# Softmax input and layer norms of a four-layer kernel: fill and maximum per head, two norms folded into the products around them

## The chip, the cores and the metric

One Trainium2 chip; the kernel runs on 8 of its cores at once, each core on one of the eight batch entries, with no exchange between them. The metric is the device time in microseconds of the slowest core. Engines: TensorE (PE, with its weight loads as PEld), VectorE (DVE), ScalarE (ACT), GpSimd (POOL) and SyncE (SP), which issues the transfers.

## The reference

Four layers in a row on `x` (8 x 128 x 256), with a context `ctx` (8 x 128 x 256). Layers 0 and 1 are a non-local block and a 16-head attention with instance norms; layer 3 is a recurrent (RWKV-like) block. The change lies in layer 2, a decoder block with self attention, cross attention and a feed-forward (S = 128 rows, 256 channels, 16 heads of 16):

```
def attention(q, k, v, mask):
    scores = einsum('bhqd,bhkd->bhqk', q, k) / sqrt(16)
    scores = scores * mask - 10000.0 * (1.0 - mask)
    return einsum('bhqk,bhkd->bhqd', softmax(scores), v)
x1  = h + attention(split(layernorm(h, ln1_s, ln1_b) @ w_qkv + b_qkv), ltor_mask) @ w_ao + b_ao
q   = layernorm(x1, ln2_s, ln2_b) @ w_q + b_q
x2  = x1 + attention(q, split(encoder @ w_kv + b_kv), cross_mask) @ w_co + b_co
out = x2 + gelu(layernorm(x2, ln3_s, ln3_b) @ w1 + b1) @ w2 + b2
```

All biases and norm scales are general (none is zero or one).

## The kernel before

Everything of one batch entry stays in SBUF. Each engine has one stream written out by hand, in order, and the streams meet through semaphores (`then_inc`, `wait_ge`); a wait holds all that stands behind it on its engine. TensorE's `keep_warm(n, bank)` are products of zeros that fill its gaps. The eight PSUM banks are handed on by the same semaphores.

Layer 1's attention (about 16 to 34 us) runs per head: TensorE scores, VectorE row maxima (L696), GpSimd splits the negated maxima of each pair of heads into two bf16 parts (L386, L387), TensorE puts them into the score product through the identity in bf16 (`maxima`, L1124), ScalarE exponentials. GpSimd casts the identity to bf16 (L378) right ahead of the first split.

Layer 2, the order of work for one attention `a` (0 self, 1 cross):
- `ln(i, x, ...)` on VectorE: statistics (L773, L775), ScalarE square root (L525), reciprocal (L777), normalised rows `XH` (L778); TensorE transposes both halves (`turn_ln`, L1216); ScalarE scales and shifts half 0 to `LNT` (L533), VectorE half 1 (L782).
- TensorE projects queries (`of_queries`, L1229), keys and, late, values; VectorE and ScalarE evict the queries twice each, once per parity of the head, with the bias (`QT`, L788, L540).
- Scores of four heads at a time (t = 0..3, L1263). VectorE masks a block of four heads (`masked`, L797, one 128x512 instruction), VectorE (blocks 0 and 3, L803) or GpSimd (blocks 1 and 2, L412) adds the fill, and VectorE takes the four negated row maxima (`maxima`, L809). ScalarE runs one exponential per head (L550) with its row sum.
- TensorE turns the probabilities (L1306), VectorE copies them out (`PT2`, L827, L847, half a block on ScalarE), TensorE forms the context (L1281), the reciprocal sums are spread, turned (L1287) and multiplied in (L833), and the output product adds onto the residual in one bank (L1320).

Then `ln(1)` or `ln(2)` starts from that bank. After the second attention come the feed-forward's two products (L1339, L1345) with eight gelus on ScalarE between (L570), the copies of two columns of the encoder states (L883) and layer 3's first norm. While the second attention runs, GpSimd multiplies layer 3's mixing weights (L431, L432).

## Time and profile before

| | |
|---|---|
| time, median of 3 runs (lowest to highest) | 121.06 us (120.81 to 121.53) |
| the profiled execution: its time | 121.91 us |
| its span, slowest core; all cores | 120.1 us; 118.2 to 120.1 |
| busy of the span: PE, DVE, ACT, POOL | 88%, 63%, 55%, 23% |
| granted TensorE clock | 1.000 on all cores |

The span runs from the first to the last instruction of the slowest core; the time holds some 1.8 us more around it. PE's busy share holds the products of zeros. Shares are means over stages with different limits, so they say little on one stage. The trace rows below are from this one execution, on that core, in microseconds from the span's start unless marked ns.

### The profile page before, as it was taken

To read this page: it belongs to the slowest core of one execution; us is meant where nothing else is said; L and a number is where in the kernel's file an instruction comes from. 1 tells how busy PE (TensorE), PEld (TensorE's weight loads), DVE (VectorE), ACT (ScalarE), POOL (GpSimd) and SP (SyncE) were. 2 spreads that over 40 slices of the span, in tenths; PEclk is the share of its full clock that TensorE was granted. 3 is DMA by queue.
4 is the path that set the end of the run, shared out by engine and by line. 5 is a ranking of instruction groups with operands and counts; after the bars stand their busy time and mean duration, and the time that the engine had idled before them with its cause. 6 is when DMAs were issued, how large, how long until landed. Compare 5 with 4: busy or idle time off the path is not lost.

```text
span 120.1 us, 2479 instructions; the slowest of 8 cores (118.2 to 120.1 us)
## 1 busy us (share of the span) xinstructions
PE 106.0 (88%) x941; PEld 74.3 (62%) x941; DVE 75.6 (63%) x204; ACT 65.8 (55%) x184; POOL 27.2 (23%) x53
## 2 busy tenths in 40 slices
PE   6949787999999798979889879899899999998790
PEld 4726444555348676555666546698677999575480
DVE  4047757998256749995659975400629599953732
ACT  2202355897767172996474986576635733231560
POOL 4010204332870502600005920000005419100000
PEclk9999999999999999999999999999999999999999
DMA  2266789999997310000000000000000000000001
GB/s 88 36 178 126 181 276 309 326 289 284 352 327 289 120 53 0 0 0 5 0 0 0 0 5 0 0 0 0 0 5 3 0 5 5 0 0 0 0 0 44
DMA packets 4094, 9.93 MB, mean 83 GB/s; under 512 B 1041, under 2 KB 2674, under 8 KB 3698
## 3 DMA queue, kind: packets, MB, share of 16 engines
q1 hardware_dynamic: 4072, 9.77, 26.4%
q8 instruction: 7, 0.11, 0.4%
q14 instruction: 5, 0.04, 0.1%
q10 hardware_dynamic: 10, 0.00, 0.0%
HBM read 9.64 MB, written 0.13 MB: 81 GB/s over the span
## 4 chain that ended last, share of the span: by engine, by line
PE 52%; ACT 15%; DVE 13%; DMA 11%; SPq 4%; issue 3%; POOL 0%; DVEq 0%
DMA IDENT<-in_masks_dram 11%; ACT AREA L550 10%; PE PS L1022 5%; PE PS L1138 4%; PE PS L1152 4%; PE PS L1339 3%; PE PS L1386 3%; PE PS L1345 3%; DVE AREA L797 2%; PE PS L1010 2%; PE PS L1320 2%; DVE XH L778 2%; PE PS L1229 2%; DVE BST L773 2%; PE PS L1380 2%
## 5 line engine op out<-in xcount | busy, mean ns | idle before, releaser
L1022 PE MATMUL PS<-FILLER 128*128 128x256 bf16 x237 | 34.6, 282 | 1.2 <-POOL FILLER L369 0.9
L1022 PEld LDWEIGHTS PS<-FILLER 128*128 128x128 bf16 x237 | 22.2, 101 | 8.2 <-issue 2.3
L550 ACT ACTIVATE AREA<-AREA,NMX 128x128 f32<-128x128 f32 x32 | 12.3, 388 | 4.1 <-DVE NMX L809 4.1
L696 DVE TENSOR_REDUCE NMX<-PS 128x2 f32<-128x512 f32 x16 | 10.3, 683 | 1.6 <-PE PS L1110 1.5
L503 ACT ACTIVATE AREA<-PS 128x512 f32<-128x512 f32 x16 | 9.0, 596 | 2.3 <-PE PS L1138 2.0
L412 POOL TENSOR_TENSOR AREA<-AREA,FILL 128x512 f32<-128x512 f32 x4 | 5.0, 1273 | 20.2 <-DVE AREA L797 20.2
L1306 PE MATMUL PS<-IDENT,AREA 128*128 128x128 f32 x32 | 5.2, 285 | 1.5 <-ACT AREA L550 0.7
L437 POOL TENSOR_TENSOR WORK<-WORK,SX 128x256 f32<-128x256 f32 x2 | 1.4, 724 | 21.4 <-ACT WORK L585 21.4
L797 DVE SCALAR_TENSOR_TENSOR AREA<-PS,MASKS 128x512 f32<-128x512 f32 x8 | 5.5, 686 | 1.0 <-PE PS L1263 0.9
L550 ACT ACTIVATION_READ_ACCUMULATOR AREA<-AREA,NMX 128x1 f32 x32 | 6.0, 187 | 0.0
L809 DVE TENSOR_REDUCE NMX<-AREA 128x4 f32<-128x512 f32 x8 | 5.5, 684 | 0.5 <-POOL AREA L412 0.5
L1138 PE MATMUL PS<-QS,KS 64*128 64x256 bf16 x32 | 5.5, 272 | 0.2 <-ACT QS L497 0.2
L1306 PEld LDWEIGHTS PS<-IDENT,AREA 128*128 128x128 f32 x32 | 3.4, 140 | 3.6 <-ACT AREA L550 2.2
L1110 PE MATMUL PS<-KS,QS 64*128 64x256 bf16 x32 | 5.0, 271 | 0.3 <-ACT QS L489 0.2
L533 ACT ACTIVATE LNX<-PS,col 128x128 f32<-128x128 f32 x5 | 2.3, 455 | 5.3 <-PE PS L1216 5.3
L883 DVE COPY LNX<-ENC 128x2 f32<-128x2 f32 x2 | 0.2, 166 | 7.4 <-PE PS L1345 7.4
L1152 PE MATMUL PS<-AREA,VV 128*32 128x256 f32 x64 | 4.9, 390 | 0.0
L921 DVE TENSOR_TENSOR_SCAN AREA<-WORK,PS 128x512 f32<-128x512 f32 (+1 forms) x5 | 4.8, 990 | 0.0
L1263 PE MATMUL PS<-KT,QT 32*128 32x128 f32 x64 | 4.0, 320 | 0.7 <-DVE AREA L797 0.6
L477 ACT ACTIVATE KS<-PS,col 128x512 bf16<-128x512 f32 x3 | 2.0, 690 | 4.1 <-PE PS L1037 4.1
L1138 PEld LDWEIGHTS PS<-QS,KS 64*128 64x128 bf16 x32 | 1.8, 94 | 3.7 <-ACT AREA L503 1.8
L1216 PE MATMUL PS<-IDENT,XH 128*128 128x128 f32 x10 | 2.2, 300 | 2.1 <-DVE XH L778 2.1
(276 smaller groups left out, 230.2 us busy)
## 6 DMA issues: line engine op xcount, KB each, us to landing
W<-in_w_ff_dram SPq DMA_DIRECT2D x2, 1024.0 KB, 12.4
W<-in_w_dram SPq DMA_DIRECT2D x1, 2048.0 KB, 15.3
WH<-in_wh_dram SPq DMA_DIRECT2D x2, 768.0 KB, 16.3
SEL<-in_sel_dram SPq DMA_DIRECT2D x1, 704.0 KB, 15.5
row<-in_rows_dram SPq DMA_DIRECT2D x1, 640.0 KB, 17.9
WO<-in_wo_dram SPq DMA_DIRECT2D x1, 512.0 KB, 15.7
BITS<-in_bits_dram SPq DMA_DIRECT2D x2, 192.0 KB
fst<-in_first_dram SPq DMA_DIRECT2D x1, 256.0 KB, 3.0
```

Source lines behind the costliest of these rows:

```text
L412: g.tensor_tensor(SM[:, a, hs, :], SM[:, a, hs, :], FILL[:, a, :].unsqueeze(1).to_broadcast([P, 4, C]), ALU.add).then_inc(sc_filled, 1)
L503: s.activation(PT[:, h, :, :], pair(3 + h % 2), ACT.Exp, scale=float(D1) ** -0.5).then_inc(t_exp, 1)
L550: last = s.activation(SM[:, a, h, :], SM[:, a, h, :], ACT.Exp, bias=NMX2[:, a, h:h + 1], accum_out=RS2[:, a, n:n + 1])
L696: v.tensor_reduce(NMX[:, :, h], pair(h % 3), AX.X, ALU.max, negate=True).then_inc(s_max, 1)
L797: v.scalar_tensor_tensor(out=SM[:, a, 4 * k:4 * k + 4, :], in0=PS[:, SCORES_AT[k][0]:SCORES_AT[k][0] + G, SCORES_AT[k][1]:SCORES_AT[k][1] ...
L809: v.tensor_reduce(NMX2[:, a, 4 * k:4 * k + 4], SM[:, a, 4 * k:4 * k + 4, :], AX.X, ALU.max, negate=True).then_inc(sc_nmax, 1)
L921: v.tensor_tensor_scan(columns(ST3), WS[:, e, 0:n, :].rearrange("p j c -> p (j c)"), kv, 0.0, ALU.mult, ALU.add).then_inc(st_ready, 1)
L1022: mm(pair(bank)[:, 0, :].rearrange("p (r n) -> p r n", r=2), FILLER[:, :], FILLER[:, :].unsqueeze(1).to_broadcast([P, 2, P]), start=True, ...
L1110: last = mm(PS[:, h % 3, q * N:(q + 1) * N], QS[r:r + ROWS1, m, q * 128:(q + 1) * 128], KS[r:r + ROWS1, m, :], start=True, stop=True)
L1138: last = mm(PS[:, 3 + h % 2, k * N:(k + 1) * N], KS[r:r + ROWS1, m, k * 128:(k + 1) * 128], QS[r:r + ROWS1, m, :], start=True, stop=True)
L1152: last = mm(PS[32 * i:32 * i + 32, 6 + j % 2, (j // 2) * N:(j // 2 + 1) * N], VV[:, k, VC * h:VC * h + 32], PT[:, h, k, :], start=(k == 0) ...
L1306: last = tr(PS[:, bank, g * C:(g + 1) * C], SM[:, a, 4 * k + g, :], IDENT[:, :])
```

## The change

Layer 2 is rewritten in these parts:
- **Fill and maximum per head.** GpSimd's fills and VectorE's four-head fills and maxima go. Per head one `tensor_tensor_reduce` adds the fill, negates and takes the minimum into `NMX2`; each exponential waits for its own head (and uses `scale=-1.0`).
- **Evictions placed anew.** VectorE evicts both parities of a query block at once; of the turned probabilities VectorE copies blocks 0, 1 and 3, ScalarE block 2; both turned sums go to ScalarE; the values of self attention go through ScalarE's `VE` and GpSimd.
- **Norms 1 and 2 folded** (the second and the third of the layer). The output weights and the residual are centred ahead (ScalarE sums their columns or biases, GpSimd subtracts), and TensorE forms the centred result already turned in two banks (`after_context_turned`), beside the plain one. ScalarE and VectorE only scale it by the norm's weight. The deviation is applied later: for the cross attention as the mask step's scalar, for the feed-forward by VectorE to the first product's result (`U`, with a row of deviations made by TensorE). The norm's shift becomes biases: `LQ`, added to the queries by a product with a diagonal of deviations, and `FB` for the gelu.
- **The feed-forward's bias product** `ln3_b @ w1` in two batches of four blocks (`ff_bias`), one ahead of the first norm, one ahead of the last scores of cross attention.
- Some fillers are dropped or set anew, some semaphores merged (the masks, the second rows and the output weights share `mid_in`; `W1` has its own `w1_in`), and the copies of the encoder's columns move ahead of the feed-forward's end.

```diff
 # gpsimd, behind IDENT_B
+            for a, name in enumerate(("bq_self", "bq_cross")):
+                o = COLS[name][0]
+                g.tensor_tensor(BQS[:, 2 * a:2 * a + 2], col[:, o:o + 4:2], col[:, o + 1:o + 4:2], ALU.add).then_inc(bqs_ready, 1)
+            pool.wait_ge(bqs_ready, 2)
+            for e in range(2):
+                last = g.tensor_scalar(DBQ[:, e, :], IDENT[:, :], BQS[:, 2 + e:3 + e], None, ALU.mult)
+            last.then_inc(dbq_ready, 1)
...
-            pool.wait_ge(fill_ready, 1)
-            fills(0)
-            fills(1)
+            def residual_centred(a, to, x):
+                g.tensor_scalar(to, x[:, :], BMV[:, a, 0:1], MB[:, a:a + 1], ALU.subtract, ALU.add).then_inc(centred_ready, 1)
+            def wo_centred(a):
+                pool.wait_ge(row_means, a + 2)
+                for c in range(2):
+                    last = g.tensor_scalar(WOC[:, a, c, :], WO[:, a, c, :], WOM[:, a, c:c + 1], None, ALU.add)
+                last.then_inc(centred_ready, 1)
...
+            residual_centred(0, X2BC, X2B)
+            wo_centred(0)
+            pool.wait_ge(ve_ready, 2)
+            values(0, "bv_self")
+            wo_centred(1)
+            pool.wait_ge(res_copied, 1)
+            g.tensor_tensor(X3B[:, :], XN[:, :], rv("b_co"), ALU.add).then_inc(res_ready, 1)
+            pool.wait_ge(res_ready, 1)
+            residual_centred(1, X3BC, X3B)
 # scalar
+            for i, name in enumerate(("b_ao", "b_co")):
+                last = s.activation(JUNK[:, i, :], rv(name), ACT.Copy, scale=-1.0 / N, accum_out=MB[:, i:i + 1])
...
+            def ln_folded(i, name):
+                act.wait_ge(ln_tr, LN_TR[i][0])
+                s.activation(LNT[:, i, 0, :], PS[:, XT_BANK[0], 0:C], ACT.Copy, scale=cv(name)).then_inc(ln_act, 1)
+                ln_scale(i)
+                if i == 1:
+                    s.activation(XN[:, :], PS[:, AO_BANK, 0:N], ACT.Copy).then_inc(res_copied, 1)
+            def column_sum(a, c):
+                last = s.activation(JUNK[:, 2 + 2 * a + c, :], WO[:, a, c, :], ACT.Copy, scale=-1.0 / N, accum_out=WOM[:, a, c:c + 1])
...
-                for k in range(4):
-                    act.wait_ge(sc_nmax, 4 * a + k + 1)
-                    for h in range(4 * k, 4 * k + 4):
+                for h in range(H2):
+                    act.wait_ge(sc_nmax, H2 * a + h + 1)
...
+                act.wait_ge(p_tr, 5 * a + 3)
+                s.activation(PT2[:, a, 8:12, :], quarter(PT_BANK[2]), ACT.Copy).then_inc(p_out_act, 1)
 # vector
+            def ln_folded(i, x, name, scaled):
+                step(v.bn_stats(BST[:, i, :], x))
+                v.bn_aggr(BMV[:, i, :], BST[:, i, :]).then_inc(ln_var, 1)
+                dve.wait_ge(ln_tr, LN_TR[i][1])
+                v.tensor_scalar(LNT[:, i, 1, :], PS[:, XT_BANK[1], 0:C], cv(name, 1), None, ALU.mult).then_inc(ln_dve, 1)
+                dve.wait_ge(ln_std, i + 1)
...
+                    v.tensor_scalar(DIAG[:, i - 1, :], IDENT[:, :], VEP[:, i:i + 1], None, ALU.mult).then_inc(ln_hat, 1)
...
+                    for h in range(G * k, G * k + G):
+                        v.tensor_tensor_reduce(SM[:, a, h, :], SM[:, a, h, :], FILL[:, a, :], -1.0, -LOWEST, ALU.add, ALU.min,
+                                               NMX2[:, a, h:h + 1]).then_inc(sc_nmax, 1)
+                for k in range(4):
+                    masked(k)
+                    filled(k)
...
+            for j in range(FF // N):
+                dve.wait_ge(ff_mm, j + 1)
+                v.tensor_tensor(U[:, 2 * j:2 * j + 2, :], half(4 + j, 0), RSDB[:, :].unsqueeze(1).to_broadcast([P, 2, C]),
+                                ALU.mult).then_inc(ff_scaled, 1)
 # tensor
+            def ff_bias(n):
+                bank, at = FB_AT[n]
+                for i, o in enumerate(FB_OF[n]):
+                    for c in range(2):
+                        last = mm(PS[:, bank, at + i * FB_N:at + (i + 1) * FB_N], W1[:, c, o * P:(o + 1) * P],
+                                  cv("ln3_b", c).to_broadcast([P, FB_N]), start=(c == 0), stop=(c == 1))
...
-                keep_warm((20, 14, 14, 14, 14)[i], 5)
+                if i == 0:
...
+                    pe.wait_ge(w1_in, 16)
+                    ff_bias(0)
+                keep_warm((0, 14, 14, 14, 14)[i], 5)
...
+                def query_bias(e):
+                    mm(PS[:, 4 + e, 0:C], block_of(LQ, e), DIAG[:, 0, :], start=False, stop=True).then_inc(qe_mm, 1)
...
+                pe.wait_ge(ct_ready, 2 * a + 2)
+                after_context(1).then_inc(ao_mm, 1)
+                after_context_turned(0, 1).then_inc(ln_tr, 1)
+                after_context_turned(1, 0)
+                last = after_context_turned(1, 1)
+                last.then_inc(ln_tr, 1)
...
             attention(0)
-            turn_ln(1)
             attention(1)
-            turn_ln(2)
```

## Rows read from the trace of the kernel before

**Rows 1.** The cores: span and mean granted clock, the slowest core.

```profile
core 1: 120.1 us, clock 1.000
```

**Rows 2.** The chain that ended last, layer 2: start, duration, engine, tile, line.

```profile
45.08 0.70 DVE AREA L797
...
47.87 6.28 ACT AREA L550 x32
...
54.84 0.57 PE PS L1281 x16
55.42 0.26 PE PS L1287
...
57.25 0.43 DVE BST L773
...
62.06 0.70 DVE AREA L797
...
74.23 0.43 DVE BST L773
...
77.18 3.69 PE PS L1339 x32
80.87 3.47 PE PS L1345 x16
84.36 0.24 DVE LNX L883 x2
```

**Rows 3.** VectorE's timeline, pairs of independent instructions: start, duration of the pair.

```profile
51.84 0.48 DVE L733 TENSOR_TENSOR V<-PS,row 128x128 f32<-128x128 f32 x2
...
90.24 0.61 DVE L891 SCALAR_TENSOR_TENSOR WORK<-PS,col,SX 128x128 f32<-128x128 f32 x2 [2.30 <-PE PS L1364]
```

**Rows 4.** Groups by line and shape: busy us, mean ns of one, idle before.

```profile
L827 DVE COPY AREA<-PS 128x512 f32<-128x512 f32 x6 | 3.9, 680 | 0.0
L921 DVE TENSOR_TENSOR_SCAN AREA<-WORK,PS 128x512 f32<-128x512 f32 x3 | 3.5, 1205 | 0.0
L431 POOL TENSOR_SCALAR QS<-MW,col 128x160 f32<-128x160 f32 x2 | 1.4, 686 | 0.0
L921 DVE TENSOR_TENSOR_SCAN AREA<-WORK,PS 128x256 f32<-128x256 f32 x2 | 1.3, 668 | 0.0
L423 POOL TENSOR_TENSOR V<-VE,row 128x128 f32<-128x128 f32 x2 | 0.9, 462 | 0.0
L878 DVE SCALAR_TENSOR_TENSOR X0S<-SX,col,LNX 128x128 f32<-128x128 f32 x2 | 0.6, 350 | 0.0
L754 DVE TENSOR_TENSOR EX<-EX,SQ 128x128 f32<-128x128 f32 x2 | 0.6, 286 | 0.2 <-ACT SQ L509 0.2
```

**Rows 5.** ScalarE's timeline around the first norm, with the idle time ahead of each.

```profile
40.62 0.29 ACT L525 ACTIVATE VEP<-BMV,eps 128x1 f32<-128x1 f32 x1 [1.41 <-DVE BMV L775]
42.30 0.46 ACT L533 ACTIVATE LNX<-PS,col 128x128 f32<-128x128 f32 x1 [1.38 <-PE PS L1216]
42.77 1.28 ACT L537 ACT_TABLE_LOAD   x1
```

**Rows 6.** The issue of W1, and the landing times of the feed-forward's two weights.

```profile
15.56 1.05 SPq L347 DMA_DIRECT2D W<-in_w_ff_dram  x1
...
W<-in_w_ff_dram SPq DMA_DIRECT2D x2, 1024.0 KB, 12.4
```

**Rows 7.** Timeline of GpSimd and TensorE where layer 1's exponentials begin.

```profile
19.27 0.29 POOL L378 CAST IDENT_B<-IDENT 128x128 bf16<-128x128 f32 x1 [5.93 <-DMA IDENT<-in_masks_dram]
...
19.92 0.20 POOL L386 CAST NMP<-NMX 128x4 bf16<-128x4 f32 x1 [0.37 <-DVE NMX L696]
...
21.17 0.28 PE L1124 MATMUL PS<-QS,IDENT_B 128*128 128x256 bf16 x1
```

**Rows 8.** Timeline of VectorE and GpSimd in layer 3, with and without overlap.

```profile
90.89 0.43 DVE L896 TENSOR_TENSOR WORK<-WORK,LNX 128x256 f32<-128x256 f32 x1
...
92.84 0.72 POOL L437 TENSOR_TENSOR WORK<-WORK,SX 128x256 f32<-128x256 f32 x1
92.84 1.00 DVE L896 TENSOR_TENSOR WORK<-WORK,LNX 128x256 f32<-128x256 f32 x1
```

More of the change, by code:

```diff
@@ L61 @@
 STACK_BANK = ((2, 3, 4, 5), (0, 1, 6, 7))
-LATE = 10
+LATE = 9
+FIRST_MM = {name: i + 1 for i, name in enumerate(("pg", "k", "mt", "th", "at", "y", "v", "q"))}
 FIRST_ACT = dict(mt=1, th=2, at=3)
+FOLDED_MM = dict(query_bias=1, ff_bias=(2, 3), deviations=4)
+FB_OF = ((0, 1, 2, 3), (4, 5, 6, 7))
+FB_AT = ((0, 0), (2, N))
+FB_N = 64
+LN_TR = (1, (2, 3), (4, 5), 6, 7)
+CENTRED = dict(residual_self=1, wo_self=2, wo_cross=3, residual_cross=4)
 COLS = {}
@@ L404, in _, with values @@
             g.tensor_tensor(XN[:, :], XN[:, :], MF[:, :], ALU.mult).then_inc(xn_ready, 1)
-            def fills(a):
-                for k in POOL_FILLS:
-                    pool.wait_ge(sc_masked, 4 * a + k + 1)
-                    hs = slice(4 * k, 4 * k + 4)
-                    g.tensor_tensor(SM[:, a, hs, :], SM[:, a, hs, :], FILL[:, a, :].unsqueeze(1).to_broadcast([P, 4, C]),
-                                    ALU.add).then_inc(sc_filled, 1)
-            pool.wait_ge(rows_b_in, 16)
+            def values(a, bias):
+                for par in range(2):
+                    pair_of = lambda x: x.rearrange("p (h r d) -> p h r d", r=2, d=D2)[:, :, par, :]
+                    to = V2[:, a, :, par * D2:(par + 1) * D2].rearrange("p (h r) d -> p h r d", r=2)[:, :, par, :]
+                    last = g.tensor_tensor(to, pair_of(VE[:, :]), pair_of(rv(bias)), ALU.add)
+                last.then_inc(v2_ready, 1)
+            pool.wait_ge(mid_in, 48)
             pool.wait_ge(x2_ready, 1)
@@ L723, in _ @@
             sums_out(1)
[L725 removed]
+            dve.wait_ge(mid_in, 48)
             v.tensor_scalar(FILL[:, :, :], MASKS[:, :, :], -1.0, 10000.0, ALU.add, ALU.mult).then_inc(fill_ready, 1)
[L728 to L734 removed]
             sums_out(2)
@@ new lines, in attention, with queries @@
+            def attention(a):
+                def queries(e):
+                    dve.wait_ge(qe_mm, 2 * a + e + 1)
+                    o = COLS["parity"][0]
+                    parity = col[:, o:o + 2].unsqueeze(2).to_broadcast([P, 2, C])
+                    src = PS[:, 4 + e, 0:C].unsqueeze(1).to_broadcast([P, 2, C])
+                    if a == 1:
+                        v.tensor_tensor(QT[:, a, 2 * e:2 * e + 2, :], src, parity, ALU.mult).then_inc(qt_dve, 1)
+                        return
+                    v.scalar_tensor_tensor(out=QT[:, a, 2 * e:2 * e + 2, :], in0=src, scalar=BQS[:, 2 * a + e:2 * a + e + 1], in1=parity,
+                                           op0=ALU.add, op1=ALU.mult).then_inc(qt_dve, 1)
+                if a == 0:
+                    dve.wait_ge(bqs_ready, 1)
+                    dve.wait_ge(fill_ready, 1)
+                queries(0)
+                if a == 0:
+                    dve.wait_ge(ke_mm, 2)
+                    v.tensor_scalar(KT[:, 0, 0, :], half(6, 0)[:, 0, :], cv("bk_self"), None, ALU.add).then_inc(kt_dve, 1)
+                queries(1)
@@ new lines, in attention @@
+                turned(0, range(G), 1)
+                turned(1, range(G), 2)
+                keep_warm(5, 7)
+                pe.wait_ge(sc_masked, 4 * a + 4)
+                pe.wait_ge(*((biased, 1) if a == 0 else (res_ready, 1)))
+                mm(PS[:, AO_BANK, 0:N], IDENT[:, :], (X2B, X3B)[a][:, :], start=True, stop=False)
+                pe.wait_ge(centred_ready, CENTRED[("residual_self", "residual_cross")[a]])
+                mm(PS[:, XT_BANK[0], 0:C], block_of((X2BC, X3BC)[a], 0), IDENT[:, :], start=True, stop=False)
@@ L1312, in attention @@
+                turned(2, range(G), 3)
+                turned(3, (0, 1), 4)
+                context(0)
+                mm(PS[:, XT_BANK[1], 0:C], block_of((X2BC, X3BC)[a], 1), IDENT[:, :], start=True, stop=False)
+                turned(3, (2, 3), 5)
+                pe.wait_ge(rr_ready, 2 * a + 1)
+                pe.wait_ge(p_out, 3 * a + 2)
+                sums_turned(0)
                 context(1).then_inc(cx_mm, 1)
```

356 lines of the change are left out of this document (193 added, 163 removed).

## The prediction

> **What bounds the kernel now.** I read the cores first: the slowest ends at 120.1 us, with the full clock [rows 1]. Then the chain that ended last, in order of time, for where the two attentions and the feed-forward sit on it [rows 2]. The reader is to see one pattern twice, 17.0 us apart. From the first masking (45.08) to the last exponential (47.87 + 6.28 = 54.15) it is 9.07 us: VectorE masks, fills and takes maxima for 2.79, then ScalarE runs sixteen exponentials, 0.39 each. From there to the statistics of the next norm (57.25) it is 3.10 us of transposes, context and output product; from these to the next masking (62.06) 4.81 us, a chain of small steps through three engines: statistics, square root, reciprocal, normalising, transposes, scaling, query product. After the second attention the statistics start at 74.23 and the feed-forward's second product ends at 84.34: 10.11 us, of which 7.16 are two unbroken runs of TensorE. So ScalarE's exponentials are the pace inside an attention and latency between; a gain must come from starting the exponentials earlier or from a shorter chain between. Last I read the timelines of VectorE and GpSimd, for what the moved work meets.
>
> **Fill and maximum.** Per block of four heads there is now one masking (0.70) and four instructions that each add the fill to one head and reduce it. The fused instruction is nowhere in the trace. Two independent two-input instructions of its shape take 0.48 together, 0.286 alone, so 0.20 apart; two scalar-tensor-tensor ones, which do two operations like it, take 0.61 together, so 0.26 to 0.27 apart [rows 3, 4]. I take 0.25, near the second, as it has two operations but no scalar from a tile; ends 0.21 and 0.39 (below). A block is then 0.72 + 4 x 0.25 = 1.72 us of VectorE against 4 x 0.39 = 1.56 of ScalarE: VectorE becomes the pace. The last block's first maximum comes 3 x 1.72 + 0.72 + 0.25 = 6.13 after the first masking; a hand-over and four exponentials add 1.67: 7.80 instead of 9.07. Two attentions: -2.54. Each further 0.01 costs about 0.3 us over both; at 0.21 ScalarE is still the pace.
>
> **The tail of an attention.** VectorE's last maximum now comes 0.92 before the last exponential ends; before, it was through at 51.84 against 54.15 [rows 2, 3]. Behind it on VectorE wait a copy (0.68 [rows 4]), a reciprocal and its spread (some 0.45) and a second copy. Only then, 1.0 after the last exponential, can TensorE turn the first sums (0.26), run two context blocks (0.57), turn the second sums (0.26) and run the last block (0.43 with its end): 2.5. A context multiply with its hand-over (0.35) and the output product (0.75) make it 3.60, where 3.06 were taken to that product's end [rows 2]. The third copy and both sums' evictions, now on ScalarE, lie beside this. Two attentions: +1.08.
>
> **Second layer norm.** Normalising, transposes and their waits leave the path: TensorE builds the centred residual already turned, in four more calls of two passes behind the output product. From that product's end: the first turned half is there after 0.2; ScalarE's table load (1.28 and a first use of 0.20 [rows 5]) starts behind its last eviction, 1.1 before, and ends at 0.38; scaling 0.38. VectorE's statistics and its half end at 1.07; with the hand-over the query product starts at 1.17. By 0.11 a pass (3.69 / 32 [rows 2]) it takes 0.44 per half and the rank-one bias 0.22 per half; three fillers take 0.32, scores and hand-over 0.56: 3.37 instead of 4.85. Gain 1.48. The square root and its diagonal (until 1.34) lie beside the first half's product; the copy of the residual and GpSimd's centring too, needed only later in that attention. That VectorE now evicts all four query blocks, 0.45 per pair, falls into its wait for scores.
>
> **Third layer norm and feed-forward.** 1.17 as above, first product 3.65, the row of deviations 0.22, the residual 0.43, second product 3.47, its end 0.16: 9.10 instead of 10.14 from the output product. Gain 1.04. VectorE's scalings (0.43 each, as for any 256 columns [rows 8]) follow each pair of products within 0.6 us and the gelus run in time: the last is needed 2.6 us after the second product starts. The copies of the encoder's columns, 0.24 ahead of the next statistics [rows 2], move under it: 0.20.
>
> **Work ahead of the first norm.** ScalarE's two bias means (about 0.49 each: 0.39 for 128 columns with a sum, some 0.1 for 128 more) fit in its 1.41 us of idleness; three column sums behind the square root (1.47) meet 1.38, so up to 0.1 is lost; without the cover all five are 2.45 [rows 5]. TensorE's bias products (1.3, and sixteen passes of 64 columns, 0.05 to 0.11 each) stand where twenty fillers stood in front of a wait: 0 to 0.1. I take 0 for both. W1, issued at 15.56, took some 12.4, so its wait at 39 is free; the three transfers of the merged wait are issued ahead of it [rows 6]. The second bias batch sits in front of the last scores of cross attention: 1.8 us at most, in a gap of about 2.2.
>
> **GpSimd, first stall.** Two sums and two scalings of the identity now stand between the cast of the identity and the splitting of the second pair's maxima. On the slowest core that cast runs at 19.27, when the identity lands; the split follows at 19.92, and TensorE comes to use it at 21.17 [rows 7]. The new work is 2 x 0.20 and 2 x 0.55 (0.686 for 160 columns, scaled to 128 [rows 4]): the split starts at 21.15 and, with its second step, is done at 21.65: +0.50, on a stretch where TensorE has no gap behind. Bounds: 0 where the identity lands early, 0.9.
>
> **GpSimd, second stall.** The fused instruction reads two tiles in SBUF. A two-input VectorE instruction of 256 columns took 0.43 alone and 1.00 when a GpSimd one of 0.72 started with it [rows 8]: it stood still. In self attention the values (2 x 0.46) and the centring of the second output weights (2 x about 1.0) now run from about 47.5, amid the fills; in cross attention the four products of the mixing weights (about 0.5 to 0.7 each) do [rows 4]. If VectorE stands still for each of them, less what passes under maskings, which read one tile in SBUF, that is 2.30 and 1.45; if GpSimd is the one that waits, 0. I take half, +1.90, as either may come first. The Trainium skill, SBUF — State Buffer, "Who interferes with whom", calls this port pair an exclusive lock, for which the loser waits in full; the 1.00 against 0.43 agrees, and by the rule the term would lie nearer 3.75.
>
> **Sum:** -2.54 + 1.08 - 1.48 - 1.04 - 0.20 + 0.50 + 1.90 = -1.78 us. The profiled execution took 121.91 (span 120.1 and 1.8 around it), 0.85 above the median of the runs; it would take 120.1, the median 121.06 - 1.78 = 119.3.
>
> **Rivals.**
> *The fused instruction is cheap and the ports matter little.* At 0.21 per head the terms before the two stalls sum to -5.4; with half the port stall 118.0, with none 116.1. For it: the 0.20 of two-input instructions. Against: two operations and a result per row. 0.20.
> *It runs at half rate (ends slower).* An instruction that carries a value from element to element exists in this trace: the scan takes 1.205 for 512 columns and 0.668 for 256 [rows 4], 2.1 ns per column more. An add costs (0.43 - 0.286) / 128 = 1.1 [rows 4, 8]; doubling adds 0.13 to 0.14 and gives 0.34 to 0.39 per head. Then the fill takes 9.0 to 9.6 and gains nothing, and the terms before the stalls sum to -1.3 or more: 122.2 and up. The time is no longer below that of now from 0.31 per head on. Against: a scalar-tensor-tensor with both inputs in SBUF took 0.350 [rows 4], and two with one in PSUM 0.61 together [rows 3], so the inputs alone don't halve it. 0.20. The Trainium skill, Vector Engine (DVE) Microarchitecture Reference, "Points that are easy to get wrong", says that such instructions with two sources in SBUF that aren't bf16 run at half throughput, as no port is left for the accumulator; the 0.350 is of one without an accumulator, and no run here shows one with it.
> *The ports lock in full.* 3.75 instead of 1.90: 121.1, no change. 0.18.
> *The folded norms give nothing*, because the table load, late by 1.3 more, holds the turned halves in both norms and eats their 2.5: 121.8. Against: it starts 1.1 ahead of the product's end by my sum. 0.05.
> The forecast has 0.37.
>
> **Chances and range.** A difference under 0.5% (0.6 us) can't be told from none here. Alone the forecast spans 118.1 to 120.5 (0.34 of its 0.37 faster, 0.03 the same). With the rivals: faster 0.34 + 0.20 + 0.02 = 0.56; the same 0.03 + 0.10 + 0.02 + 0.01 = 0.16; slower 0.06 + 0.18 + 0.04 = 0.28 (lock, half rate, norms, in this order). The range 116.7 to 122.6 leaves out the cheapest end of the first rival and the dearest of the second, about 0.1 each.
>
> **What would show it.** Per-head instructions on VectorE 0.25 apart, more beside GpSimd. First masking to last exponential 7.8 to 9.5. From the output product's end to the next masking 3.4, to the end of the feed-forward's second product 9.1. The split on GpSimd at 21.2 on a core whose identity lands after 19. It is wrong if the per-head spacing passes 0.31, or if the scaling of the turned halves waits for ScalarE's table.

## The result, and the profile after

| | before | after |
|---|---|---|
| median of four runs, us | 121.03 (120.81 to 121.53) | 117.94 (117.79 to 118.06) |
| ratio, 95% interval | | 0.9738 (0.9706 to 0.9771) |
| profiled execution, us | 121.91 | 117.90 |

The changed kernel is 3.1 us faster. That is inside the range of the prediction and on its side, but the forecast had 1.8: its two terms for GpSimd were far too dear. The median lies just below the 118.1 to 120.5 that the forecast spans alone, in the part of the range that the prediction gave to its first rival. Times and ratios, here and below, are of executions in the faster of the program's two states.

The cores come first, as in [rows 1]:

```profile
core 1: 114.1 us, clock 0.999
...
core 3: 115.9 us, clock 1.000
```

The slowest differs from the fastest by 1.8 us, and all of it lies ahead of the first norm: its input `X2` is ready between 37.34 and 39.13 us, by core. From there to the first statistics of layer 3 every core takes 41.15 to 41.17 us, and in the kernel before 44.58 to 44.68. This stretch is therefore the finest measure here, and the stages below are cut from it. A stage ends where an instruction of VectorE starts or ScalarE's last exponential ends (by its own start and length: 0.10 earlier than the end of the chain's row in [rows 2], which holds the read of its row sum too). Medians of the eight cores, us:

```
stage                                      before   after   forecast of the change
X2 ready -> first masking                    5.18    5.21    0
self: first masking -> last exponential      8.97    8.04   -1.27 and its share of the stall
      -> statistics of norm 2                3.21    3.57   +0.54
      -> first masking of cross attention    4.80    3.57   -1.48
cross: first masking -> last exponential     8.96    7.94   -1.27 and its share of the stall
      -> statistics of norm 3                3.21    3.74   +0.54
      -> statistics of layer 3              10.28    9.08   -1.24
sum                                         44.61   41.16
layer 3's statistics -> end                 35.61   35.62
```

VectorE's timeline of the changed kernel on core 3, self attention (start, duration, line, operation, tiles), answers to the masking in [rows 2] and to the pairs of [rows 3]. Line 903 is the masking, line 912 the fused instruction, line 921 a copy in the tail, line 941 the last reciprocal.

```profile
44.34 0.69 DVE L903 SCALAR_TENSOR_TENSOR AREA<-PS,MASKS 128x512 f32<-128x512 f32 x1 [0.17 <-PE PS L1401]
45.07 0.29 DVE L912 CUSTOM_DVE_ANT_0 AREA<-AREA,FILL 128x128 f32<-128x128 f32 x1
45.28 0.08 DVE L912 DVE_READ_ACCUMULATOR2_ANT NMX<- 128x1 f32 x1
45.28 0.28 DVE L912 CUSTOM_DVE_ANT_0 AREA<-AREA,FILL 128x128 f32<-128x128 f32 x1
...
45.92 0.68 DVE L903 SCALAR_TENSOR_TENSOR AREA<-PS,MASKS 128x512 f32<-128x512 f32 x1
...
47.07 0.54 DVE L912 CUSTOM_DVE_ANT_0 AREA<-AREA,FILL 128x128 f32<-128x128 f32 x1
...
47.54 0.54 DVE L912 CUSTOM_DVE_ANT_0 AREA<-AREA,FILL 128x128 f32<-128x128 f32 x1
...
48.01 0.68 DVE L903 SCALAR_TENSOR_TENSOR AREA<-PS,MASKS 128x512 f32<-128x512 f32 x1
...
49.16 0.47 DVE L912 CUSTOM_DVE_ANT_0 AREA<-AREA,FILL 128x128 f32<-128x128 f32 x1
...
51.34 0.68 DVE L921 COPY AREA<-PS 128x512 f32<-128x512 f32 x1
...
52.92 0.19 DVE L941 RECIPROCAL RR<-RS 128x8 f32<-128x8 f32 x1
...
55.95 0.43 DVE L866 BATCH_NORM_STATS2 BST<-PS 128x6 f32<-128x256 f32 x1 [0.89 <-PE PS L1459]
...
56.62 0.35 DVE L870 TENSOR_SCALAR LNX<-PS,col 128x128 f32<-128x128 f32 x1
```

The fused instruction of a head is called a head below. Heads start 0.21 apart (45.07, 45.28); the read of the accumulator, 0.08, lies inside. A block takes 45.92 - 44.34 = 1.58 on VectorE, four exponentials of 0.39 take 1.56 on ScalarE. Three heads are longer, 0.54, 0.54 and 0.47. GpSimd's timeline of the same stretch shows what stood beside them, and ScalarE's what the tail and norm 2 wait for:

```profile
46.93 1.00 POOL L445 TENSOR_TENSOR V<-VE,row 128x128 f32<-128x128 f32 x2 [3.02 <-ACT VE L627]
47.91 2.02 POOL L463 TENSOR_SCALAR KS<-WO,WOM 128x256 f32<-128x256 f32 x2
```

```profile
45.40 0.40 ACT L620 ACTIVATE AREA<-AREA,NMX 128x128 f32<-128x128 f32 x1
...
46.46 0.38 ACT L627 ACTIVATE VE<-PS 128x256 f32<-128x256 f32 x1 [0.18 <-PE PS L1376]
...
51.99 0.39 ACT L620 ACTIVATE AREA<-AREA,NMX 128x128 f32<-128x128 f32 x1
...
54.61 1.28 ACT L636 ACT_TABLE_LOAD   x1
...
56.17 0.37 ACT L587 ACTIVATE LNX<-PS,col 128x128 f32<-128x128 f32 x1
```

The first exponential starts 1.06 after the masking, 2.79 before [rows 2]. The table load ends at 55.89, its half of the turned norm at 56.54, VectorE's at 56.97: the load does not bind. TensorE's timeline has the query product next, 1.17 after the statistics at 55.95, with its bias (line 1354), three fillers and the scores (line 1401):

```profile
57.12 0.68 PE L1347 MATMUL PS<-LNX,WH 128*128 128x128 f32 x4
...
58.31 0.39 PE L1354 MATMUL PS<-SQ,SD 128*128 128x128 f32 x2
...
58.95 0.50 PE L1401 MATMUL PS<-KT,QT 32*128 32x128 f32 x8
```

The last group answers to [rows 7]: GpSimd where layer 1's exponentials begin. The identity has landed by 13.90, its two scalings (line 410) are done at 15.78, and the split (line 419) waits for VectorE until 19.72.

```profile
13.90 0.29 POOL L403 CAST IDENT_B<-IDENT 128x128 bf16<-128x128 f32 x1
...
14.59 1.19 POOL L410 TENSOR_SCALAR DBQ<-IDENT,BQS 128x128 f32<-128x128 f32 x2
19.72 0.20 POOL L419 CAST NMP<-NMX 128x4 bf16<-128x4 f32 x1 [3.94 <-DVE NMX L775]
```

### The profile page after: what moved, and what is told of

It reads as the page before. It is cut to its first block, busy times and chain, and to the rows that moved or that the text cites. A ratio compares the mean times of both kernels' runs of the same rounds, so it can differ in the third digit from the quotient of the medians.

```text
span 114.6 us, 2602 instructions; the slowest of 8 cores (114.1 to 115.9 us)
## 1 busy us (share of the span) xinstructions
PE 107.0 (93%) x960; PEld 79.0 (69%) x960; DVE 76.2 (66%) x257; ACT 69.0 (60%) x197; POOL 31.8 (28%) x63
## 4 chain that ended last, share of the span: by engine, by line
PE 86%; DVE 5%; ACT 4%; issue 2%; DVEq 0%; POOL 0%; ACTq 0%; POOLq 0%
PE PS L1121 16%; PE PS L1237 4%; PE PS L1251 4%; PE PS L1432 3%; PE PS L1488 3%; PE PS L1316 3%; PE PS L1401 3%; PE PS L1538 3%; PE PS L1497 3%; PE PS L1109 2%; PE PS L1420 2%; PE PS L1209 2%; PE PS L1347 2%; PE PS L1459 2%; PE PS L1532 2%
## 5 line engine op out<-in xcount | busy, mean ns | idle before, releaser
L1121 PE MATMUL PS<-FILLER 128*128 128x256 bf16 x190 | 28.7, 285 | 1.1 <-POOL FILLER L393 0.9
L1121 PEld LDWEIGHTS PS<-FILLER 128*128 128x128 bf16 x190 | 17.8, 102 | 7.3 <-issue 2.3
L912 DVE CUSTOM_DVE_ANT_0 AREA<-AREA,FILL 128x128 f32<-128x128 f32 x32 | 8.4, 317 | 0.3
L1432 PE MATMUL PS<-IDENT,AREA 128*128 128x128 f32 x32 | 4.7, 278 | 0.0
L1488 PE MATMUL PS<-LNX,W 128*128 128x128 f32 x32 | 4.0, 277 | 0.1
L1401 PEld LDWEIGHTS PS<-KT,QT 32*128 32x128 f32 x64 | 2.5, 182 | 2.1 <-issue 1.1
L1488 PEld LDWEIGHTS PS<-LNX,W 128*128 128x128 f32 x32 | 3.7, 192 | 0.3 <-issue 0.3
L1538 PE MATMUL PS<-V,SEL 128*128 128x127 f32 x32 | 3.9, 275 | 0.0
L1316 PE MATMUL PS<-col,W 128*128 128x64 f32 x32 | 3.9, 275 | 0.0
L463 POOL TENSOR_SCALAR KS<-WO,WOM 128x256 f32<-128x256 f32 x4 | 3.8, 970 | 0.0
```

Of the source, the lines that this page charges most:

```text
L912: v.tensor_tensor_reduce(SM[:, a, h, :], SM[:, a, h, :], FILL[:, a, :], -1.0, -LOWEST, ALU.add, ALU.min, NMX2[:, a, h:h + 1]).then_inc(sc_ ...
L1121: mm(pair(bank)[:, 0, :].rearrange("p (r n) -> p r n", r=2), FILLER[:, :], FILLER[:, :].unsqueeze(1).to_broadcast([P, 2, P]), start=True, ...
L1316: last = mm(PS[:, bank, at + i * FB_N:at + (i + 1) * FB_N], W1[:, c, o * P:(o + 1) * P], cv("ln3_b", c).to_broadcast([P, FB_N]), start=(c ...
L1401: last = mm(PS[:, bank + g, o:o + C], QT[32 * g:32 * g + 32, a, t, :], KT[32 * g:32 * g + 32, a, t // 2, :], start=True, stop=True)
L1432: last = tr(PS[:, PT_BANK[k], g * C:(g + 1) * C], SM[:, a, 4 * k + g, :], IDENT[:, :])
L1488: last = mm(PS[:, 4 + o // 2, (o % 2) * C:(o % 2 + 1) * C], W1[:, c, o * P:(o + 1) * P], LNT[:, 2, c, :], start=(c == 0), stop=(c == 1))
```

## The experiments

All are edits of the changed kernel. The stages are medians of eight cores of one profile, in us; the ratio is to the kernel before on the same chip. The columns are the stages of the table above without the first, which is 5.21 in every one of these kernels and is counted in the sum; `ff` is the stage that ends with layer 3's statistics. The whole time also holds when `X2` comes, which the edits do not touch and which scatters by more than most of them are worth; the sum of the stages does not.

```
kernel                self  tail  norm2 cross tail  ff    sum    time    ratio to before
changed kernel        8.04  3.57  3.57  7.94  3.74  9.08  41.16  117.94  0.9738 (0.9706 to 0.9771)
wait for the block    8.34  3.42  3.57  8.58  3.42  9.08  41.62  118.55  0.9768 (0.9745 to 0.9790)
GpSimd out of fills   7.80  3.42  3.57  7.94  3.75  9.08  40.77  117.71  0.9699 (0.9671 to 0.9728)
four extra, one tile  7.91  3.57  3.57  7.94  3.75  9.08  41.03  117.78  0.9713 (0.9692 to 0.9734)
not fused            10.14  3.42  3.57 10.54  3.42  9.08  45.39  122.35  1.0103 (1.0070 to 1.0136)
values later          8.05  3.57  3.57  7.94  3.75  9.07  41.16  117.80  0.9720 (0.9678 to 0.9761)
out, later, split     7.50  3.75  3.57  7.59  3.65  9.08  40.35  117.37  0.9684 (0.9655 to 0.9713)
norm 2 plain          8.04  3.47  4.80  7.82  3.80  9.08  42.23  118.83  0.9805 (0.9772 to 0.9839)
twelve short, 1 tile  8.39  3.75  3.57  7.94  3.74  9.08  41.67  118.46  0.9775 (0.9741 to 0.9809)
heads + 1 column      8.12  3.61  3.57  7.95  3.74  9.08  41.28  118.06  0.9751 (0.9715 to 0.9787)
tail order            7.50  3.51  3.57  7.58  3.64  9.07  40.11  116.78  0.9632 (0.9589 to 0.9675)
four extra, two tiles 8.67  3.57  3.57  7.94  3.75  9.08  41.79  118.00  0.9743 (0.9705 to 0.9781)
heads + 128 columns   8.87  3.89  3.57  8.58  3.96  9.08  43.17  119.92  0.9910 (0.9876 to 0.9944)
```

The theory after the result: VectorE and ScalarE set the pace of the fills together, the fused instruction is what the gain of the fills rests on, the norm's gain is its shorter chain, and GpSimd beside the fills costs little. The rivals: that ScalarE alone is the pace, or that the stalls are dear and hidden.

**Fused, but the exponentials wait for the block.**

```diff
-                    act.wait_ge(sc_nmax, H2 * a + h + 1)
+                    act.wait_ge(sc_nmax, H2 * a + G * (h // G) + G)
```

> The fused instructions stay, but ScalarE's exponentials of a block of four heads wait for the block's fourth maximum, as they did before the change. Theory (VectorE's blocks of 0.72 + 4 x 0.21 = 1.57 us are as long as ScalarE's four exponentials, 1.56, so what is lost at the last block's start is lost at the end): the first exponential of each block can start 3 x 0.21 = 0.63 later, the last exponential ends 0.6 to 0.9 later in each attention, part of it given back in the tail, where VectorE has had 0.6 us of copies to finish after the last exponential: 0.6 to 1.6 us slower in all. Rival (the gain of the fill came from fewer VectorE passes alone, the start per head is hidden): no change, within 0.2 us.

The stretch is 0.46 longer: last exponentials 0.30 and 0.64 later, tails 0.15 and 0.32 shorter. That is below the theory's 0.6 to 1.6, and not the rival's nothing. What the start per head gives is mostly paid back in the tail, where VectorE still copies.

**Not fused.** Fill and maximum are two instructions per block, both on VectorE, and the exponentials wait for the block.

```diff
-                    for h in range(G * k, G * k + G):
-                        v.tensor_tensor_reduce(SM[:, a, h, :], ...)
+                    step(v.tensor_tensor(SM[:, a, 4 * k:4 * k + 4, :], ..., ALU.add))
+                    v.tensor_reduce(NMX2[:, a, 4 * k:4 * k + 4], ..., ALU.max, negate=True).then_inc(sc_nmax, G)
```

> The rest of the change stays; fill and maximum are again two VectorE instructions for each block of four heads, both on VectorE, and the exponentials wait for the block. Theory (VectorE is as much the pace as ScalarE): a block is masking 0.72 + fill 0.72 + maximum 0.62 = 2.06 instead of 1.57, the last block's maximum comes 4 x 2.06 = 8.2 after the first masking instead of 5.9 for its first head, so the last exponential ends 9.9 after the masking instead of 8.0; the tail gets 0.3 to 0.6 back: 2.6 to 3.4 us slower in all, as much as the whole change gave. Rival (most of the change's gain is in the norms, the fill's part is small): 1.5 us slower or less.

4.23 longer, more than expected, and about 1% slower than the kernel before, which had GpSimd fill two of four blocks. VectorE's timeline shows the block of 2.12:

```profile
44.38 0.69 DVE L903 SCALAR_TENSOR_TENSOR AREA<-PS,MASKS 128x512 f32<-128x512 f32 x1 [0.17 <-PE PS L1402]
45.10 0.69 DVE L911 TENSOR_TENSOR AREA<-AREA,FILL 128x512 f32<-128x512 f32 x1
45.89 0.69 DVE L913 TENSOR_REDUCE NMX<-AREA 128x4 f32<-128x512 f32 x1
46.50 0.68 DVE L903 SCALAR_TENSOR_TENSOR AREA<-PS,MASKS 128x512 f32<-128x512 f32 x1
```

Against the kernel that waits for the block, the fusing alone is worth 45.39 - 41.62 = 3.77.

**Slower heads.** A memset behind each fused instruction, first of 1 column, then of 128.

```diff
                                                NMX2[:, a, h:h + 1]).then_inc(sc_nmax, 1)
+                        v.memset(WORK[:, h * C:(h + 1) * C], 0.0)
```

> A memset of one column on VectorE stands behind each of the fused instructions, so that a head takes about 0.06 us more (0.27 instead of 0.21). Theory (VectorE's block of 1.57 us is as long as ScalarE's of 1.56, so that every further time per head shows): 13 heads lie ahead of the last block's first exponential, 0.8 us per attention, less up to 0.3 that the tail and the second scores' wait hide: 1.0 to 1.6 us slower than the changed kernel. Rival (at 0.21 ScalarE is still the pace, as the prediction has it for that value, with room): 0.4 us or less.

> A memset of 128 columns on VectorE stands behind each of the fused instructions (the one of one column hardly changed their spacing), so that a head takes some 0.10 to 0.15 us more. Theory (VectorE's block of 1.57 us is as long as ScalarE's of 1.56): the last exponential comes 13 times the added spacing later in each attention, 1.3 to 1.9 us, and the kernel, with up to 0.3 us per tail given back, is 2.0 to 3.6 us slower than the changed one; near a spacing of 0.33 the whole gain would be spent, where the prediction had 0.31. Rival (at 0.21 ScalarE is the pace and has room): half of that or less.

The first missed its aim: the memset slipped into the overlap, heads came 0.22 apart, and 0.12 was added. With 128 columns they come 0.29 to 0.30 apart (VectorE's timeline, block 2):

```profile
48.87 0.17 DVE L914 MEMSET WORK<- 128x128 f32 x1
48.95 0.23 DVE L912 CUSTOM_DVE_ANT_0 AREA<-AREA,FILL 128x128 f32<-128x128 f32 x1
49.10 0.09 DVE L912 DVE_READ_ACCUMULATOR2_ANT NMX<- 128x1 f32 x1
49.16 0.17 DVE L914 MEMSET WORK<- 128x128 f32 x1
49.24 0.23 DVE L912 CUSTOM_DVE_ANT_0 AREA<-AREA,FILL 128x128 f32<-128x128 f32 x1
```

0.08 more per head makes the last exponentials 0.83 and 0.64 later, where 13 x 0.08 would be 1.04, and the tails 0.32 and 0.22 longer, not shorter: 2.01 in all, 0.25 per 0.01 us of a head. Some of the added time is hidden in each fill, but the rival, room on ScalarE, is not borne out: the whole is at the low end of the theory's 2.0 to 3.6.

**GpSimd out of the fills.**

```diff
-            values(0, "bv_self")
-            wo_centred(1)
+            values(0, "bv_self", (2 * G, 3 * G))
+            pool.wait_ge(sc_nmax, H2)
+            wo_centred(1)
...
                 for par in range(2):
+                    if behind:
+                        pool.wait_ge(sc_nmax, behind[par])
...
             pool.wait_ge(late_in, 16 * LATE)
+            pool.wait_ge(sc_nmax, 2 * H2)
```

> GpSimd's work is kept out of the fills: the two halves of the values run under the maskings of blocks 2 and 3, the centring of the second output weights behind the last fill of self attention, the four products of the mixing weights behind the last fill of cross attention. Theory (a GpSimd instruction costs the fused head that it meets 0.2 to 0.26 us, 1.0 us of VectorE in all on the traced core, about half of it hidden behind ScalarE): no head is longer than 0.30, VectorE ends its fills 0.7 earlier in self attention and 0.3 earlier in cross attention, and the kernel is 0.4 to 1.0 us faster. Rival one (ScalarE alone sets the pace, the stalls are hidden): within 0.2 us. Rival two (the stall that the prediction put at 1.90 is there in full, but hidden in rows that the trace shows as ordinary): 1.5 us or more faster.

0.39 shorter, at the lower edge of the theory: no long head is left, self attention gives 0.24 and its tail 0.15. Cross attention gives nothing: TensorE starts its last scores behind the bias product, and VectorE now stands idle for 0.27 us ahead of the last masking (TensorE's and VectorE's timelines, core 3):

```profile
62.39 2.00 PE L1320 MATMUL PS<-col,W 128*128 128x64 f32 x16
64.32 0.50 PE L1405 MATMUL PS<-KT,QT 32*128 32x128 f32 x8
```

```profile
64.89 0.75 DVE L907 SCALAR_TENSOR_TENSOR AREA<-PS,RSD,MASKS 128x512 f32<-128x512 f32 x1 [0.27 <-PE PS L1405]
```

So 0.39 is the price that the kernel pays for the stall that the prediction put at 1.90.

**More work on GpSimd.** Ahead of the values of self attention stand four extra instructions of 256 columns with one tile and a scalar, or twelve of 64 columns, or four of 256 columns with two tiles. They write a tile that nobody reads.

```diff
             wo_centred(0)
+            for i in range(4):
+                g.tensor_scalar(EXTRA[:, i, :], WO[:, 0, i % 2, :], WOM[:, 0, i % 2:i % 2 + 1], None, ALU.add)
```

> GpSimd writes four more scaled copies of the output weights (128 x 256, some 0.95 us each, to a tile that nobody reads) between the centring of the first output weights and the values of self attention, so that it is busy in about 7 us of the fills in place of 3. Theory (each GpSimd instruction costs one fused head 0.2 to 0.26 us): two more heads hit in the first block and two in the second, 0.8 to 1.0 us more on VectorE, and the kernel 0.6 to 1.2 us slower. Rival one (the ports lock in full, for as long as GpSimd runs): the fills lose most of 4 us, 2.5 us or more slower. Rival two (hidden behind ScalarE): within 0.2 us.

> GpSimd gets about 4 us more work in the fills of self attention, as in the kernel with four extra writes of 256 columns, but as twelve writes of 64 columns. Theory, formed on the run with four extra writes (a fused head is held up once for each GpSimd instruction that begins beside it, not for as long as GpSimd runs; one that begins beside a masking costs nothing): of twelve starts some six fall on fills, 0.15 to 0.25 us each, 0.8 to 1.5 us more on VectorE, and the kernel 0.5 to 1.3 us slower than the changed kernel. Rival (what counts is the data that GpSimd moves, 768 columns against 1024): no change, within 0.2 us, as with the four long ones.

> GpSimd gets four more instructions of 256 columns in the fills of self attention, as in the first kernel with extra writes, but each adds two tiles in SBUF (some 0.72 us each), where those were of one tile and a scalar. Theory, formed on the rows of the two kernels with extra work (a fused head ends about 0.15 us after a GpSimd instruction with two inputs in SBUF that it began beside, so it waits for it in full; beside one with a single input it loses 0.02 to 0.19): the fills of the first block, and part of the second, stand still while these four run, 0.7 to 1.5 us more on VectorE, and the first exponential 0.3 to 1.0 later; the kernel 0.5 to 1.4 us slower than the changed kernel. Rival (how many inputs GpSimd reads is of no account): no change, within 0.2 us, as with the four of one tile.

Four microseconds more of one-tile work left the stretch no longer (41.03, 0.13 shorter): the theory that each GpSimd instruction costs a head 0.2 to 0.26 fell. The theory formed on it, that each beginning counts, fell with the twelve short ones. VectorE's and GpSimd's timelines of that kernel:

```profile
45.34 0.29 DVE L915 CUSTOM_DVE_ANT_0 AREA<-AREA,FILL 128x128 f32<-128x128 f32 x1
45.55 0.31 DVE L915 CUSTOM_DVE_ANT_0 AREA<-AREA,FILL 128x128 f32<-128x128 f32 x1
...
50.21 1.08 DVE L915 CUSTOM_DVE_ANT_0 AREA<-AREA,FILL 128x128 f32<-128x128 f32 x1
51.23 0.55 DVE L915 CUSTOM_DVE_ANT_0 AREA<-AREA,FILL 128x128 f32<-128x128 f32 x1
```

```profile
44.15 6.14 POOL L473 TENSOR_SCALAR EXTRA<-WO,WOM 128x64 f32<-128x64 f32 x12
50.25 0.87 POOL L446 TENSOR_TENSOR V<-VE,row 128x128 f32<-128x128 f32 x2
51.10 1.89 POOL L464 TENSOR_SCALAR KS<-WO,WOM 128x256 f32<-128x256 f32 x2
```

Beside six microseconds of short one-tile instructions a head takes 0.31 at most. It is GpSimd that waits there. By themselves, the third of the twelve, which has a masking beside it, and the fourth, which has heads beside it:

```profile
44.98 0.44 POOL L473 TENSOR_SCALAR EXTRA<-WO,WOM 128x64 f32<-128x64 f32 x1
45.39 0.70 POOL L473 TENSOR_SCALAR EXTRA<-WO,WOM 128x64 f32<-128x64 f32 x1
```

On all eight cores these instructions take 0.44 with no head beside them, 0.56 with two and 0.69 to 0.71 with four; the 256-column ones of the kernel with four extra take 0.92 with none and 1.17 with four. So the two engines do get in each other's way, and with the short ones GpSimd bears most of it; beside a 256-column one a head lost up to 0.27 too.

Beside the two of the values, which read two tiles, one head takes 1.08: it ends 0.17 after GpSimd's pair. The next, beside the centring (one tile, 256 columns), takes 0.55. So the 0.51 that this kernel lost came mainly from the values, pushed into the last block. The third kernel tests that; its two timelines:

```profile
42.59 0.69 DVE L906 SCALAR_TENSOR_TENSOR AREA<-PS,MASKS 128x512 f32<-128x512 f32 x1 [0.17 <-PE PS L1404]
43.32 0.36 DVE L915 CUSTOM_DVE_ANT_0 AREA<-AREA,FILL 128x128 f32<-128x128 f32 x1
43.62 0.80 DVE L915 CUSTOM_DVE_ANT_0 AREA<-AREA,FILL 128x128 f32<-128x128 f32 x1
44.35 0.81 DVE L915 CUSTOM_DVE_ANT_0 AREA<-AREA,FILL 128x128 f32<-128x128 f32 x1
45.08 0.28 DVE L915 CUSTOM_DVE_ANT_0 AREA<-AREA,FILL 128x128 f32<-128x128 f32 x1
```

```profile
42.13 2.87 POOL L473 TENSOR_TENSOR EXTRA<-WO 128x256 f32<-128x256 f32 x4
```

The four end at 42.85, 43.54, 44.27 and 45.00; three heads end at 43.68, 44.42 and 45.15, each 0.15 after one of them. The masking, with one tile in SBUF, is not touched. VectorE lost 1.12 in this block; the stretch is 0.63 longer than the changed kernel's and 0.76 longer than with the four of one tile. The whole time, 118.00, shows little of it: the interval of its ratio overlaps that of the changed kernel, and the stretch is the better measure.

**Norm 2 as it was.**

```diff
-            ln_folded(1, after_attention, "ln2_s", False)
+            ln(1, after_attention, ("ln2_s", "ln2_b"),
+               lambda: v.tensor_tensor(X3B[:, :], after_attention, rv("b_co"), ALU.add).then_inc(res_ready, 1))
...
+            turn_ln(1)
             attention(1)
```

> The changed kernel with the second layer norm as it was: normalised on VectorE, transposed on TensorE, scaled and shifted, with the residual's bias added on VectorE; the turned residual, its bias and the copy of the product fall away for this norm, the centred weights are still made. Theory (the fold is worth what it takes out of the chain): statistics to next masking 4.8 instead of 3.57, 1.2 us slower, and the tail of self attention 0 to 0.2 shorter: 1.0 to 1.3 us slower in all. Rival one (the prediction's 1.48, the whole of it). Rival two (the table load of ScalarE or the load on GpSimd takes the gain of the fold away elsewhere in the attention): 0.5 us slower or less.

1.07 longer: statistics to masking 4.80 again, as before the change; the tail and the fills of cross attention give 0.1 each back. The fold of this norm is worth 1.23 in its stage and 1.07 in the kernel. Neither rival holds: the prediction's 1.48 is not reached, and what is given back elsewhere is 0.16 and not most of the gain.

**Values later, alone and with GpSimd quiet and the bias split; the tail's order.** The second has `VALUES_BEHIND = 2`, GpSimd's waits from above, and 4 of the bias product's 16 passes moved ahead of the queries; the third adds the last two edits below, to TensorE's order.

```diff
-VALUES_BEHIND = 1
+VALUES_BEHIND = 2
...
-                keep_warm(4, 5)
+                if i == 1:
+                    ff_bias(1, range(0, 1))
+                else:
+                    keep_warm(4, 5)
...
-                            ff_bias(1)
+                            ff_bias(1, range(1, 4))
...
-                keep_warm(5, 7)
...
-                mm(PS[:, XT_BANK[1], 0:C], block_of((X2BC, X3BC)[a], 1), IDENT[:, :], start=True, stop=False)
                 turned(3, (2, 3), 5)
+                mm(PS[:, XT_BANK[1], 0:C], block_of((X2BC, X3BC)[a], 1), IDENT[:, :], start=True, stop=False)
```

> The changed kernel with one edit: ScalarE takes the values out of PSUM behind the third head's exponential, where it need not stand for them, and not behind the second's. Theory (in self attention VectorE, held up by GpSimd, comes as late to the last block as ScalarE; either hides the other): masking to last exponential 8.0 as before, within 0.1 us in all. Rival (ScalarE alone is the pace): 0.27 us faster, as between the two kernels in which GpSimd is out of the way.

> As the kernel that keeps GpSimd out of the fills, with two edits more: ScalarE takes the values out of PSUM behind the third head's exponential and not the second's, and the second batch of the feed-forward's bias product is split, 4 of its 16 passes in the place of four fillers ahead of cross attention's queries and 12 where all 16 stood. Theory (with the stalls gone, self attention waits for ScalarE, which stands 0.27 us for the values, and cross attention for the bias product in front of its last scores): masking to last exponential 7.55 instead of 7.80 in self attention, 7.6 instead of 7.94 in cross attention, in all 0.5 to 0.7 us faster than without the two edits, and 0.9 to 1.1 faster than the changed kernel. Rival (the tails, in which VectorE copies for 0.6 us after the last exponential, take it back): under 0.2 us from the two edits.

> As the kernel with GpSimd out of the fills, the values later and the bias product split, with two edits to TensorE's order in the tail of both attentions: the five fillers behind the second block's transposes fall away, and the second half of the turned residual comes behind the last two heads' transposes and not ahead of them. Theory (with the exponentials earlier the tail waits for TensorE, whose last two transposes start 0.75 us after the last exponential, behind the first context block and that half residual): they start 0.15 to 0.4 after it, and each tail gets 0.2 to 0.6 us shorter, from 3.75 and 3.65: 0.5 to 1.1 us faster than without, about 116.3 to 117.0. Rival (VectorE's copies or ScalarE's copy of the third block hold the tail as long): under 0.2 us.

Alone, the values' place is worth nothing: 41.16 again. With GpSimd quiet the same edit takes 0.30 off the fills of self attention, and the split 0.35 off those of cross attention, as expected to 0.05; but self attention's tail takes 0.33 back, and 0.42 is left of the two, all of it in cross attention. The order of the tail gives 0.24, half of the least expected, and all of it in self attention's tail. The last two transposes of self attention do start 0.15 after the last exponential; now VectorE's copies hold the tail, as I read its timeline (the second copy of either attention and, behind a reciprocal, the last one, line 947, with no idle time between):

```profile
50.94 0.68 DVE L925 COPY AREA<-PS 128x512 f32<-128x512 f32 x1
...
51.69 0.69 DVE L947 COPY AREA<-PS 128x512 f32<-128x512 f32 x1
...
65.73 0.68 DVE L925 COPY AREA<-PS 128x512 f32<-128x512 f32 x1
...
66.44 0.67 DVE L947 COPY AREA<-PS 128x512 f32<-128x512 f32 x1
```

This kernel is the fastest: 116.78, ratio 0.9632, a stretch 1.05 shorter than the changed kernel's.

## Why the prediction was right, and where it was off

**Fill and maximum.** Sized 0.25 a head, measured 0.21: the low end, and the first rival's value. The gain was still smaller than forecast: with GpSimd out of the way the two fills take 7.80 and 7.94 where 8.97 and 8.96 were taken, 2.19 less and not 2.54. Left out were ScalarE's stand for the values (0.30, by the pair of kernels) and the bias product ahead of cross attention's last scores (0.35), whose cover the prediction counted before the fills became faster; it had that product at 1.8 us at most, and from its start to the scores it took 1.93 (62.39 to 64.32). At 0.21 it held ScalarE to be the pace; by the slower heads both engines are. Apart from GpSimd's, this is the term that is off by the largest amount, 0.35.

**Half rate.** Refuted: 0.21 for two operations with both inputs in SBUF and a result per row. The Trainium skill, Vector Engine (DVE) Microarchitecture Reference, "Points that are easy to get wrong", says that scalar-tensor-tensor instructions with two sources in SBUF that aren't bf16 run at half throughput. Carried to this fused instruction, as the prediction did, the rule is not borne out: 0.21 is about what two-input instructions without a result per row take, 0.20 [rows 3, 4], and of that pair one input was in PSUM.

**Tail.** +1.08 forecast, +0.89 measured (0.36 and 0.53; with GpSimd out of the fills 0.21 and 0.54). The mechanism, VectorE's copies behind its last maximum, shows at 51.34 to 52.92 above.

**Second norm.** 1.48 forecast, 1.23 measured, 1.07 by putting it back. The query product started as forecast, to 0.04. From there to the masking it took 59.52 - 57.12 = 2.40 and not 2.20: the halves of the query product took 0.52 and 0.45, not 0.44 each, and 0.42 lies between the bias and the scores in place of 0.32.

**Third norm and feed-forward, encoder copies.** 1.24 forecast, 1.20 measured. No run puts this norm or the copies back, so the two are not told apart.

**First stall.** +0.50 forecast, nothing in this execution: the slowest core's identity was cast at 13.90 and not 19.27. In 104 core profiles of the changed kernel and its twelve variants the cast starts between 12.37 and 18.67, and the split stands directly behind the new work in 7. The one at 18.67 split at 20.51, 1.84 later; the forecast's row had 1.88. The delay of the split was sized right, and the case is rare. What the delay costs no run shows in full: in all 104 profiles `X2` is ready 19.19 to 19.43 after the split, so a late split comes through, but the core at 18.67 made 0.2 of it good, and its `X2` came no later (39.69) than on one whose identity was cast at 14.31 (39.69). Over 38 executions of the kernel before, on three chips, a core's span is 118.6 to 118.7 on average, over four of the changed kernel 115.2: 3.3 to 3.5 less, as the stretch alone has it with 3.45. So ahead of the first norm not much more than 0.1 was lost or won.

**Second stall.** +1.90 forecast, 0.39 measured. This is the term of the sum that failed most, and with it the step to one price for all of GpSimd's instructions. [Rows 8] show an instruction of GpSimd with two inputs; the prediction carried its price to the centring of the weights, which reads one tile and a scalar, and halved the total. The runs show the lock in full for the one kind (a head waits for GpSimd's end). For the other a head loses nothing to 0.27 us beside an instruction of 0.44 to 1.17, and GpSimd takes up to 0.26 longer: GpSimd waiting, which the prediction priced at 0, is a good part of it, beside the twelve short ones most of it. Of the four instructions of self attention only the values, 2 x 0.46, are of the first kind, and of the four products of cross attention two. VectorE lost 2 x 0.26 and 0.19 in self attention, and part of that was hidden behind ScalarE; what it lost in cross attention, 0.29, was hidden behind the bias product.

The Trainium skill, SBUF — State Buffer, "Who interferes with whom", calls the port pair that VectorE and GpSimd share an exclusive lock, and has a VectorE instruction with two inputs in SBUF contend with a GpSimd instruction that reads SBUF. The heads of 0.80 and 1.08 agree. Beside the twelve with one tile the two contend as well (0.70 for 0.44 on GpSimd), but neither stands still for the whole of the other (0.31 for 0.28 on VectorE), and there the measurement decides.

Without the stalls the forecast's terms give -4.18, and the kernel with GpSimd out of the fills has 40.77 - 44.61 = -3.84; the stalls were +2.40 against +0.39. So the side of the result was right for the reasons given, and its size was off by 1.67 (3.45 in the stretch against 1.78): stalls 2.01 too dear, gains 0.34 too large.

The first rival named what came out, 0.21 per head and stalls that matter little, and the result lies nearer to it than to the forecast's 119.3. Its own sum does not hold either: at 0.21 it had -5.4 ahead of the stalls, where the runs give -3.84. That its 118.0, which has half the port stall in it, is so near the measured 117.94 is chance.

## What to carry to other kernels

Before pricing a clash of VectorE and GpSimd, look at the kind of GpSimd's instruction in the row: one with two tiles in SBUF held a two-input VectorE instruction until it ended, one with a tile and a scalar for 0.27 us at most in these runs and was itself slowed, and a masking out of PSUM ran beside either untouched. Where two engines have nearly the same pace, an edit on one can be worth nothing alone (values later, 0.00) and show once the other is relieved (0.30 off the fills, which the tail took back until its order was changed too); try such edits together. And measure between two points of the trace that all cores agree on when the start of the work scatters by more than the edit is worth.

## What the runs showed that was not expected

- On GpSimd an instruction of 256 columns with two tiles took 0.72, one with a tile and a scalar from a tile 0.91 with no head beside it; one of the latter kind with 64 columns still 0.44.
- A read of the accumulator, 0.08, and a memset of one column, 0.06, lie inside the overlap of two fused instructions: sixteen of these memsets added 0.12 us to self attention and its tail and 0.01 to cross attention.
- The fill, the maximum and the masking of 512 columns each take 0.69 on VectorE, while the fused fill and maximum of 4 x 128 columns take 0.85 together.
